# First cross-attention program: K's and V's block layouts written by ScalarE, K kept scaled by 64, layer-norm statistics in other parts

**Profiler page.** One profiled execution on the slowest core, in us unless ns is written; L12 is line 12 of the kernel. 1 busy time (PEld: TensorE's weight loads), 2 busy tenths in 40 slices (PEclk: granted clock), 3 DMA queues, 4 the chain that ended last, 5 costly groups with the idle time before them and its releaser, 6 DMA issues. The chain is left out here.

```text
span 1005.5 us, 16046 instructions; the slowest of 8 cores (996.6 to 1005.5 us)
## 1 busy us (share of the span) xinstructions
PE 776.6 (77%) x5848; PEld 558.5 (56%) x5848; DVE 848.5 (84%) x1480; ACT 544.3 (54%) x798; POOL 454.3 (45%) x287
## 2 busy tenths in 40 slices
PE   2657999999999999983466666645847696799995
PEld 0436888888888888872222222223416384456563
DVE  6887898999999999965999999993758774878886
ACT  5223565665566656531587888973834362334441
POOL 4034887888888888863899500001004102000000
PEclk8675788999999999977698999986978697999998
DMA  8600000000000000004222100000004100011101
GB/s 240 194 4 4 6 7 6 28 28 9 7 7 7 10 7 7 1 1 142 89 73 74 52 1 1 0 1 22 1 3 127 48 1 2 16 49 48 48 17 42
DMA packets 36791, 35.85 MB, mean 36 GB/s; under 512 B 12258, under 2 KB 33124, under 8 KB 36708
## 3 DMA queue, kind: packets, MB, share of 16 engines
q1 hardware_dynamic: 36516, 34.25, 11.2%
q0 software_dynamic: 192, 0.52, 0.2%
HBM read 24.28 MB, written 10.49 MB: 35 GB/s over the span
## 5 line engine op out<-in xcount | busy, mean ns | idle before, releaser
L331 POOL TENSOR_TENSOR first_probs<-first_probs,wide 128x1024 f32<-128x1024 f32 x64 | 150.8, 2356 | 101.6 <-DVE wide L631 101.6
L1007 PE MATMUL psum<-w_gu,ffn_in_h 128*128 128x512 f16 x384 | 98.9, 397 | 61.5 <-ACT ffn_in_h L1091 44.4
L401 PE MATMUL psum<-first_vbd,first_probs_t 128*128 128x34 f32 x1024 | 132.6, 288 | 11.1 <-DVE wide L647 11.0
L401 PEld LDWEIGHTS psum<-first_vbd,first_probs_t 128*128 128x128 f32 x1024 | 130.3, 206 | 17.5 <-issue 17.4
L335 POOL TENSOR_TENSOR first_probs<-first_probs,first_row_max 128x1024 f32<-128x1024 f32 x64 | 120.4, 1901 | 1.8 <-DVE first_row_max L638 1.8
L518 ACT ACTIVATE first_probs<-first_probs 128x1024 f32<-128x1024 f32 x64 | 67.5, 1058 | 83.4 <-POOL first_probs L335 83.4
L1101 ACT ACTIVATE ffn_x<-psum 128x1536 f16<-128x1536 f32 x64 | 94.4, 1476 | 25.0 <-DVE ffn_in_fold L1231 21.9
L1007 PEld LDWEIGHTS psum<-w_gu,ffn_in_h 128*128 128x128 f16 x384 | 33.8, 101 | 118.0 <-ACT ffn_in_h L1091 51.7
L1716 PE MATMUL psum<-res 128*128 128x512 f16 x408 | 96.6, 388 | 1.5 <-DVE wide L2037 1.5
L627 DVE TENSOR_TENSOR first_probs<-psum,first_mask 128x1024 f32<-128x1024 f32 x64 | 77.6, 1212 | 6.9 <-PE psum L379 6.8
L638 DVE TENSOR_REDUCE first_row_max<-first_probs 128x16 f32<-128x1024 f32 x64 | 77.6, 1213 | 4.6 <-POOL first_probs L331 1.3
(11 more groups left out here) (308 smaller groups left out, 1598.4 us busy)
## 6 DMA issues: line engine op xcount, KB each, us to landing
res<-x SPq DMA_DIRECT2D x16, 512.0 KB, 9.9
h_spill<-res SPq DMA_DIRECT2D x32, 256.0 KB, 2.3
res<-expert_cols SPq DMA_DIRECT2D x17, 384.0 KB, 3.1
first_mask<-mask SPq DMA_DIRECT2D x32, 64.0 KB, 2.0
wide<-ctx_T SPq DMA_DIRECT2D x2, 512.0 KB, 8.8
x_spill<-res SPq DMA_DIRECT2D x2, 512.0 KB, 3.4
wide<-x_spill SPq DMA_DIRECT2D x2, 512.0 KB, 6.7
out<-wide SPq DMA_DIRECT2D x8, 128.0 KB, 1.9
```

The costliest lines, as they stand in the source:

```text
L331: nc.gpsimd.tensor_tensor(v, v, fill[:, t], ALU.add).then_inc(s["filled"], 1)
L401: last = nc.tensor.matmul(ps_v[:, 2 * pair:2 * pair + 2, :].rearrange("p h c -> p (h c)"), probs_t[:, t, a], vbd[:, tile // TPB, pair], st ...
L1007: last = nc.tensor.matmul(g.psum[:, 3 * j + b, :], h16[:, n % 2, k, j, :], w_gu[:, 0, k, S * b:S * (b + 1)], start=(k == 0), stop=(k == KC ...
```

**Starting point.**

| stretch, us | TensorE matmul | VectorE | ScalarE | GpSimd | granted TensorE clock | DMA share |
|---|---|---|---|---|---|---|
| 10 to 20 | 3.17 | 8.40 | 6.02 | 2.05 | 0.83 | 0.97 |
| 20 to 30 | 6.09 | 10.00 | 5.42 | 6.96 | 0.66 | 1.01 |
| 30 to 40 | 1.17 | 9.38 | 2.25 | 0.00 | 0.68 | 1.03 |
| 40 to 50 | 10.00 | 6.46 | 2.05 | 0.00 | 0.63 | 0.20 |
| 50 to 60 | 6.62 | 9.22 | 2.75 | 0.00 | 1.00 | 0.01 |
| 60 to 70 | 5.67 | 7.77 | 1.42 | 5.34 | 0.66 | 0.04 |
| 70 to 80 | 5.54 | 9.10 | 4.81 | 6.67 | 0.56 | 0.00 |
| 80 to 90 | 10.00 | 4.70 | 3.73 | 7.34 | 0.50 | 0.03 |
| 200 to 300 | 96.19 | 97.76 | 62.27 | 86.37 | 1.00 | 0.05 |

**Reference program.**

```python
def _L0_xattn_ref(decoder_input, encoder_output, mask, Wq, bq, Wk, bk, Wv, bv, Wo, bo):
    q = _split_heads(decoder_input @ Wq + bq)
    k = _split_heads(encoder_output @ Wk + bk)
    v = _split_heads(encoder_output @ Wv + bv)
    score = jnp.einsum('bhqd,bhkd->bhqk', q, k) / jnp.sqrt(jnp.float32(K))
    score = score * mask
    score = jnp.where(score == 0, jnp.float32(-1000000000.0), score)
    align = jax.nn.softmax(score, axis=-1)
    ctx = jnp.einsum('bhqk,bhkd->bhqd', align, v)
    ...
    return ctx @ Wo + bo

x = x + _L0_xattn_ref(_layernorm(x), ctx_1024, mask, ...)   # what the change touches
x = x + _L0_ffn_ref(_layernorm(x), ...)                     # quantized by a maximum over all of x
...                                                         # a second attention and a mixture of experts
```

**Patch.** K is kept scaled by 64 (its bias is scaled once, and the softmax's scale has 1/64 more), so its lo part takes one VectorE operation from PSUM and `k_raw` goes. The spreads of K leave GpSimd: ScalarE spreads both parts, those of the first two batches early (the lo part of these on VectorE), batches 2 to 7 in steps 4 to 7, batches 8 to 15 in eight pieces in steps 8 to 15. V is multiplied into whole PSUM banks of four batches, and ScalarE writes each bank in two operations. The second half of K and V is computed in steps 2 to 4, behind that step's transposes and projections. Two batches of x are loaded before Wq. The statistics are finished in parts of 8, 16 and 40 tiles, and the measuring is put at the end of steps 2 to 10.

```diff
-    SCALE = 0.25 / WS
+    SCALE = 0.25 / (WS * WS)
...
-    LOADS = (0, 1, 4, 8, 12, 16)
-    SPREAD_AT = (SC + 3, SC + 5)
+    LOADS = (0, 1, 2, 4, 6, 10, 16)
     HALF = B // 2
-    STATS = (slice(0, TPB), slice(TPB, 4 * TPB), slice(4 * TPB, NT))
-    BN_AT = {2: 9, 3: 9, 4: 10, 5: 10, 6: 10}
+    VB = 4
+    EARLY = 2
+    STATS = (slice(0, 2 * TPB), slice(2 * TPB, 6 * TPB), slice(6 * TPB, NT))
+    BN_AT = {2: 4, 3: 4, 4: 8, 5: 7, 6: 7, 7: 7, 8: 7, 9: 6, 10: 6}
+    SPREAD_MID = tuple(range(SC, SC + 2 * KC))
+    SPREAD_LATE = tuple(range(SC + 2 * KC, SC + 6 * KC))
...
-    k_raw = spare.take(F32, 2, HALF * KEYS)
...
     sp.dma_start(w_raw[:, 0], weights[0]).then_inc(w_loaded[0], 16)
+    load_x(0)
+    load_x(1)
+    sp.dma_start(w_raw[:, 2], weights[2]).then_inc(w_loaded[2], 16)
     sp.dma_start(key_bias[:, :], io["L0_xattn_bk"].rearrange("(k p) -> p k", p=P), allow_slow_non_contiguous=True).then_inc(loaded["columns"], 16)
     sp.dma_start(g.query_bias[:, :], io["L0_xattn_bq"].rearrange("(k p) -> p k", p=P), allow_slow_non_contiguous=True).then_inc(loaded["columns"], 16)
     sp.dma_start(value_bias[:, :], io["L0_xattn_bv"].rearrange("(a n) -> a n", a=1)).then_inc(loaded["value_bias"], 16)
-    load_x(0)
-    sp.dma_start(w_raw[:, 2], weights[2]).then_inc(w_loaded[2], 16)
+    sp.dma_start(w_raw[:, 1], weights[1]).then_inc(w_loaded[1], 16)
     sp.dma_start(ctx_t[:, :, key_cols(1)], ctx[:, :, key_cols(1)]).then_inc(ctx_loaded[1], 16)
-    sp.dma_start(w_raw[:, 1], weights[1]).then_inc(w_loaded[1], 16)
...
-    sp.dma_start(bias[:, :], io["L0_xattn_bo"].rearrange("(a n) -> a n", a=1).to_broadcast([P, D])).then_inc(loaded["bias"], 16)
+    load_x(2)
+    load_x(3)
     sp.dma_start(w_raw[:, 3], weights[3]).then_inc(w_loaded[3], 16)
-    load_x(1)
+    sp.dma_start(bias[:, :], io["L0_xattn_bo"].rearrange("(a n) -> a n", a=1).to_broadcast([bias.shape[0], D])).then_inc(loaded["bias"], 16)
...
-    for b in range(2, B):
+    for b in range(4, B):
...
-    pool.wait_ge(s["head_tables"], 1)
-
...
     pool.wait_ge(loaded["bias"], 16)
-    for n in range(N + SC):
-        if n in SPREAD_AT:
...
-    def values(b):
-        out = [ps[KEYS * e:KEYS * (e + 1), v_bank[b % 4], 0:PAIRS * HD] for e in range(2)]
+    def values(v):
+        def out(e, j, count):
+            return ps[KEYS * e:KEYS * (e + 1), v_bank[v], P * j:P * (j + count)]
...
-        if b == 2:
-            pe.wait_ge(s["k_lo"], 4 * KC)
-        if b >= 4:
-            pe.wait_ge(s["v_stored"], b - 3)
         for i in range(2):
             for e in range(2):
-                nc.tensor.matmul(out[e], g.ones_rows[:, 0:KEYS], heads(g.bias_rows[:, i], e), start=(i == 0), stop=False)
-        for k in range(KC):
...
+                nc.tensor.matmul(out(e, 0, VB), g.ones_rows[:, 0:KEYS], bc(heads(g.bias_rows[:, i], e), 1, VB), start=(i == 0), stop=False)
+        for j in range(VB):
+            cols = slice(KEYS * (VB * v + j), KEYS * (VB * v + j + 1))
+            for k in range(KC):
+                for i, (a, m) in enumerate(PASSES):
+                    for e in range(2):
+                        last = nc.tensor.matmul(out(e, j, 1), ctx_parts[:, a, k, cols], heads(wkv[:, 1, m, k, :], e),
+                                                start=False, stop=(j == VB - 1 and k == KC - 1 and i == 2))
...
+            else:
+                pe.wait_ge(s["v_stored"], half + 1)
...
+        else:
+            pe.wait_ge(s["v_stored"], B // VB)
...
-        if n == 1:
-            pe.wait_ge(s["ctx_lo"], 2)
...
         if live(n, SC):
             u = n - SC
             pe.wait_ge(s["q_lo"], u + 1)
-            if u in (0, N // 2):
-                pe.wait_ge(s["kbd_hi"], KC * (1 + (u >= N // 2)))
-                pe.wait_ge(s["kbd_lo"], KC * (1 + (u >= N // 2)))
+            if u == 0:
+                pe.wait_ge(s["kbd"], KC)
+                pe.wait_ge(s["kbd_early_lo"], KC)
+            if u == EARLY * TPB // PAIR:
+                pe.wait_ge(s["kbd"], 3 * KC)
+            if u == HALF * TPB // PAIR:
+                pe.wait_ge(s["kbd"], 7 * KC)
...
-        if live(n, HT):
-            u = n - HT
-            pe.wait_ge(s["normed"], u + 1)
...
+        if live(n, HT):
+            u = n - HT
+            pe.wait_ge(s["normed"], u + 1)
...
+        if n == 2:
+            pe.wait_ge(s["w_lo"], 3)
+            pe.wait_ge(s["value_bias"], 2)
+            values(0)
+        if n == 3:
+            pe.wait_ge(s["ctx_lo"], 2)
+            keys(1, 0)
+            keys(1, 1)
+            values(1)
+        if n == SC:
+            pe.wait_ge(s["k_lo"], 2 * KC)
+            values(2)
+            values(3)
...
         for h in range(KC):
             act.wait_ge(s["k_product"], KC * c + h + 1)
             nc.scalar.activation(k_parts[:, 0, h, key_cols(c)], ps[:, k_bank[c][h], :], ACT.Identity,
-                                 bias=key_bias[:, h:h + 1], scale=1.0 / WS).then_inc(s["k_hi"], 1)
-
...
+                                 bias=key_bias[:, h:h + 1]).then_inc(s["k_hi"], 1)
+    def spread(part, h, batches, heads):
+        for head in heads:
+            last = nc.scalar.activation(kbd[:, part, batches, h, head, :],
+                                        k_parts[:, part, h].rearrange("p (b k) -> p b k", k=KEYS)[:, batches], ACT.Copy,
                                         scale=g.head_col[:, head:head + 1])
-        last.then_inc(s["kbd_hi"], 1)
+        last.then_inc(s["kbd"], 1)
+    def store_values(v):
+        act.wait_ge(s["v_product"], v + 1)
+        for e in range(2):
+            out = vbd[:, VB * v:VB * (v + 1), :, VC * e:VC * e + HD]
+            last = nc.scalar.activation(out, ps[:, v_bank[v], :].rearrange("p (b a d) -> p b a d", b=VB, d=HD), ACT.Copy,
...
     contexts(0)
     split(0)
-    act.wait_ge(loaded["columns"], 32)
     split(2)
+    act.wait_ge(s["head_tables"], 2)
     keys(0)
-    act.wait_ge(s["head_tables"], 1)
-    for n in range(N + OT):
...
+    for h in range(KC):
+        act.wait_ge(s["k_hi"], h + 1)
+        spread(0, h, slice(0, EARLY), range(HPG))
+    for n in range(N + OUT):
         if live(n, PT):
             copy_out(n - PT, 0)
-        if live(n, 0):
-            u = n
-            act.wait_ge(s["stats"], 1 + (u >= TPB // PAIR) + (u >= 4 * TPB // PAIR))
...
+        if live(n, QP):
+            query_hi(n - QP)
...
-        if live(n, QP):
-            u = n - QP
...
+        if n == 1:
+            split(1)
+            contexts(1)
...
+        if live(n, 0):
+            u = n
+            act.wait_ge(s["stats"], 1 + (u >= STATS[1].start // PAIR) + (u >= STATS[2].start // PAIR))
+            if u >= 2:
...
+        if n == 2:
+            split(3)
+            act.wait_ge(s["cleared"], 8)
+            store_values(0)
+        if n == 3:
+            keys(1)
+            store_values(1)
+        if n == SC:
+            store_values(2)
+            store_values(3)
+        if n in SPREAD_MID:
+            part, h = divmod(SPREAD_MID.index(n), KC)
+            act.wait_ge(s["k_lo"], KC)
+            spread(part, h, slice(EARLY, HALF), range(HPG))
+        if n in SPREAD_LATE:
+            piece = SPREAD_LATE.index(n)
+            if piece == 0:
+                act.wait_ge(s["k_hi"], 2 * KC)
+                act.wait_ge(s["k_lo"], 2 * KC)
+            spread(piece // 4, piece // 2 % 2, slice(HALF, B), range(2 * (piece % 2), 2 * (piece % 2) + 2))
...
-            n = KC * c + h
-            dve.wait_ge(s["k_hi"], n + 1)
...
+            dve.wait_ge(s["k_hi"], KC * c + h + 1)
+            nc.vector.scalar_tensor_tensor(k_parts[:, 1, h, key_cols(c)], ps[:, k_bank[c][h], :], key_bias[:, h:h + 1],
+                                           k_parts[:, 0, h, key_cols(c)], ALU.add, ALU.subtract).then_inc(s["k_lo"], 1)
...
+    nc.vector.tensor_scalar(key_bias[:, :], key_bias[:, :], WS, None, ALU.mult)
...
-    for tile in range(TPB):
+    for tile in range(STATS[0].stop):
         last = measure(tile)
     finish(0, last)
+    measured = STATS[0].stop
     split(2, 2)
     keys(0)
-    measured = 4 * TPB
+    for h in range(KC):
+        dve.wait_ge(s["k_lo"], h + 1)
+        low = bc(k_parts[:, 1, h, 0:EARLY * KEYS].rearrange("p (b k) -> p b k", b=EARLY), 2, HPG)
+        nc.vector.tensor_tensor(kbd[:, 1, 0:EARLY, h], low, bc(g.head_mask[:, :, :], 1, EARLY), ALU.mult).then_inc(s["kbd_early_lo"], 1)
...
-        if n == 1:
-            contexts(1)
...
             nc.vector.tensor_tensor(o_parts[:, u % 2, 1], ps_o[:, :, :], o_parts[:, u % 2, 0], ALU.subtract).then_inc(s["o_lo"], 1)
         if live(n, SC):
             largest(n - SC, 1)
-        if live(n, HT):
-            u = n - HT
-            dve.wait_ge(s["h_hi"], u + 1)
-            nc.vector.tensor_tensor(h_parts[:, u % 2, 1], ps_h[:, :, :], h_parts[:, u % 2, 0], ALU.subtract).then_inc(s["h_lo"], 1)
         if live(n, QP):
             u = n - QP
             dve.wait_ge(s["q_hi"], u + 1)
```

(159 more changed lines are left out.)

**Outcome.** The edit saved 0.98% of the run time.

The changed kernel takes 997.66 us (median) against 1006.66. One of its four executions was slow (1066.82 us, one die at a clock of 0.76 to 0.77), and all ratios, and the times of kernels from here on, leave such executions out. The other three took 994.89 to 999.23 us, median 996.10. The ratio is 0.9902, 95% interval 0.9874 to 0.9931, which is 9.9 us, about half of the forecast 20.6.

What follows compares the result with a forecast made beforehand. VectorE was taken to bound the kernel. Savings of 24.7 us, plus perhaps 3 from filled gaps, against 1.5, some 4 and 4 us of losses, were put near -20 us: 986 us, range 977 to 994.

Steps and rivals of the forecast that it cites:

- 12.9 us of GpSimd holding VectorE up: Before the steady stretch: four GpSimd spreads stretch VectorE's subtraction, split and fill; removing them and the fourth's cost saves 12.9 us.
- 3.0 us of scaling passes: On VectorE in the front: the four scale-and-bias passes into the raw K go, 4 x 0.75 = 3.0 us.
- 5.5 us of V stores gone: On VectorE in the front: V's sixteen stores leave, 16 x about 0.34 of advance = 5.5 us.
- 1.0 us added: On VectorE in the front: two small early spreads and a bias scaling cost 1.0 us.
- VectorE has hardly a pause in the front: From about 11 us on VectorE hardly pauses, so VectorE work and pauses removed before the steady stretch count.
- 4.3 us of waits for V's products: In the front: VectorE's waits for TensorE at V's stores go, 0.70 five times and 0.26 three times, 4.3 us.
- 3 us more of gaps filled by the moved measuring: Steps 4 to 7: some of the moved measuring lands in fill gaps, a gain of perhaps 3 us.
- 1.5 + 4 + 4: Front losses: first statistics delayed about 1.5 us, first scores some 4, and 4 more for TensorE-limited waits and delayed ScalarE copies.
- 1.5 for the loads put first: At the start: loading two batches before Wq delays the first statistics about 1.5 us.
- The forecast 4 us for the first scores: In the front: VectorE waits some 4 us for first scores queued behind K's second half and V on TensorE.
- ScalarE's pieces fit its slack: ScalarE's spread pieces, 1.3 to 2.5 us a step, fit its slack but can delay a copy now and then.
- The clock as a rival: Front at half clock, twelve steps' ScalarE pieces delaying copies 2 us each: 24 us and more back, 1011 us; slower 0.03.

**Why the prediction was right in direction and wrong in size.**

**Main cause.** The change took 20.1 us of work from VectorE ahead of its masking of unit 10's scores, near 190 us (busy time 167.8 to 147.7 us, mean of the cores), but VectorE's idle time there rose by 9.9 us (29.6 to 39.5), so unit 10 starts 10.2 us earlier and the mean core ends 10.0 us earlier. Half of the work taken out became waiting: by what ended the waits, 3.2 us more for TensorE, 4.5 for ScalarE and 3.2 for transfers, less 1.0 in the rest. Behind unit 10 the two kernels take the same to 0.2 us.

- **The work was sized right.** I forecast 12.9 us of GpSimd holding VectorE up, 3.0 us of scaling passes and 5.5 us of V stores gone, less 1.0 us added: 20.4. Measured: 20.1. The parts fit too: K's lo part takes 6.1 us less, the split beside it 3.8, the fills 5.6, V's stores 6.3.
- **The premise that failed is that VectorE has hardly a pause in the front, so that work taken out is time gained.** In the kernel before, VectorE was idle for 22.4 us from 11 us to unit 10; from 80 to 90 us it was busy 4.70 of 10 us while TensorE was full at a clock of 0.50.
- **The step that failed was that VectorE's pauses would shrink or grow little.** I took 4.3 us of waits for V's products off, 3 us more of gaps filled by the moved measuring, and put back 1.5 + 4 + 4: a net 2.2 us of new waiting. It was 9.9. (My terms sum to -18.2 us, and I wrote "near -20" and 986: a slip of 2 us beside it.) The growth is 1.9 us up to unit 0, 3.3 from unit 1 to 2, 2.7 from unit 3 to 4, 2.1 from unit 5 to 10, -0.1 elsewhere. Up to unit 0, V's waits went as forecast, but waits for transfers grew by 3.2 us (forecast: 1.5 for the loads put first) and waits for ScalarE by 3.9 (not in the sum). The forecast 4 us for the first scores didn't come there. Behind unit 0, waits for TensorE rose from 9.0 to 16.6 us.
- **"ScalarE's pieces fit its slack" was wrong, by place and not by sum.** ScalarE is busy only about 62% in the steady stretch, but runs in order. In step 4 its V stores and spread stood behind a wait of 4.11 us for statistics and ahead of copies that TensorE needed; with the stores and spreads put first, VectorE's mean idle time from unit 1 to 2 fell from 8.6 to 1.7 us. Unit 4's scores waited for the last of four spreads, which ends step 7; with these a step earlier, 3.9 us of idle time from unit 3 to 4 became 1.1.
- **Repairing these waits did not shorten the kernel.** With stores and spreads put first the kernel took 996.27 us, with the spreads a step earlier 996.94, with both 994.72, hardly apart from the changed kernel's 996.10. The first started unit 10 4.8 us earlier and lost that behind it; the second lost its gain ahead of unit 10 already. In all three, TensorE was at a clock of 0.50 for 18 to 22 us between 120 and 250 us (5.1 in the changed kernel). With 40 idle matmuls added to both repairs, in a gap in which TensorE stood for 5.65 us, 1.3 us at half clock were left and the kernel took 989.39 us. So the fall of the clock behind that gap took back most of what the two repairs won; with it held up, the ratio to the kernel before is 0.9825, not 0.9902.
- **The clock as a rival was told wrongly.** I feared more half clock in the denser front. Up to 120 us there is less of it (46.5 us a core, not 63.6). It does harm where TensorE has no slack: at 1.00 it is busy 96% in the steady stretch, and at 0.69, with both repairs, it was busy 20.00 of 20 us while VectorE was busy 13.86. Behind the gap of 5.65 us the clock was 0.83; with the gap filled it was 1.00. The Trainium skill, page "TensorE: Matmul & The Clock Gate", Part 1, says that the low clock is the default and activity releases it; the traces agree with that.
- **The price of GpSimd's spreads depends on what they meet.** Stretched operations are there: with two spreads put back in the front, a split of 0.68 us took 2.49 and another of 1.23 took 5.08. The Trainium skill, page "GPSIMD Engine Reference", section "Key points", says that the two engines share SBUF interfaces; the trace agrees. But with K's lo part given back to GpSimd in four spreads, and half of ScalarE's pieces gone with it, VectorE's busy time rose by 7.1 us and the kernel took 994.43 us against 994.72. That exchange cost 3.2 us at unit 10 and nothing at the end. What the 12.9 us alone are worth isn't shown.
- **The place of the last statistics is not to blame.** With the last 40 tiles measured in two steps, early, the changed kernel took 997.68 us; with both repairs, 1002.51. The division into parts of 8, 16 and 40 tiles was not changed back in any run.

Open: why the clock falls at about 175 and 199 us, behind steps in which TensorE stood for 1.4 us or less. Those falls went with the added matmuls at 143 us, but no run shows by what. The added matmuls were not tried in the changed kernel without the repairs. How much of its own 9.9 us is ScalarE's order and how much TensorE's half clock at 52 to 70 us isn't separated either: with both repairs 35.6 us of idle time ahead of unit 10 were left, still 6.0 more than before the change.

**What to carry to other kernels.**

Sum the work taken off the busiest engine, but count its idle time as a term of its own, read step by step: where it already waits, as VectorE did here for 29.6 us ahead of unit 10, half of the work can come back as waiting. Work moved to an engine with slack must be placed by what stands behind it in that engine's order, not by its share of busy time. Before a wait is repaired in a kernel near TensorE's limit, look at the granted clock for 100 us behind it; here 4.26 us of idle matmuls in a gap were worth more than the two repairs.

**What the runs showed of the hardware that was not expected.**

Added matmuls made a kernel faster: in the kernel with ScalarE's stores and spreads moved ahead, 4.26 us of them took the mean core from 990.1 to 985.0 us in the profiled executions, and from 988.6 to 984.4 over three executions each.

In the profiled run of the changed kernel two cores of one die had a granted clock of 0.81 for about 120 us, while another core of that die had 1.00. Stretch 180 to 193 us of core 7, then of core 5:

```profile
180.00:193.00 13.00, 13.00 (x111) 11.56 (x110) 11.24 (x19) 8.71 (x17) 9.70 (x6) 0.81 0.15 47
```

```profile
180.00:193.00 13.00, 12.09 (x122) 11.07 (x119) 12.39 (x20) 9.39 (x18) 11.24 (x7) 1.00 0.03 8
```

TensorE is full at 0.81, and from unit 8 to 10 a step takes 12.4 us, not 11.4; core 7 was the slowest. None of the other profiled kernels shows this clock. The Trainium skill, page "TensorE: Matmul & The Clock Gate", Part 1, tells of a limiter at 13/16 of the clock for a whole die; the value agrees, but here cores 4 and 5 of the die had 1.00 between 161 and 193 us while cores 6 and 7 had 0.81, and the measurement decides.
